# One tile in 64 of keys and values fetched row by row from SyncE, in a two-layer graph transformer

## The diff under test

SyncE fetches the last tile of each second turn's second chunk (each 64th tile) into a buffer `side`, as 128 transfers of one row, whose row numbers it reads into registers from `side_r`. ScalarE copies the tile to its place in `kv_e`. GpSimd leaves that tile out. The loops take two pairs of chunks a turn, with one pair behind them. The row numbers are written to HBM in the preparation and loaded once a turn. Some tiles that only the preparation uses are given back after it.

```diff
+SIDE_PARTS = (((0, 24), (24, 44)), ((44, 68), (68, 88)), ((88, 108), (108, 128)))
+NSIDE = NCH // 4
...
+            sp.dma_start(side_f[:], row_d.rearrange("(k u e) -> k u e", u=2 * CT, e=P)[:, 2 * CT - 1, :]).then_inc(s_sidef, 16)
...
+            sp.wait_ge(s_sidei, 1)
+            sp.dma_start(side_d, side_i[:]).then_inc(s_sidef, 16)
...
+            dve.wait_ge(s_sidef, 16)
+            dve.tensor_copy(side_i[:], side_f[:]).then_inc(s_sidei, 1)
...
+        side = sb(st, "side", [P, 2 * D])
+        side_r = sb(st, "side_r", [1, P], I32)
...
-                def pair(i, tail=False):
+                def pair(j, h, tail=False):
+                    i = j * 2 + h
                     for b in range(2):
-                        filled = TAIL if tail and b else CT
+                        filled = TAIL if tail and b else CT - 1 if h and b else CT
                         pool.wait_ge(s_idx[b], i + 1)
...
-                with pool.Fori(0, NCH // 2 - 1) as i:
-                    pair(i)
-                pair(NCH // 2 - 1, tail=True)
+                with pool.Fori(0, NCH // 4) as j:
+                    for h in range(2):
+                        pair(j, h)
+                pair(NCH // 4, 0, tail=True)
...
+                def fetch_side(j, part):
+
+                    if part == 0:
+                        sp.wait_ge(s_moved, ONE + j)
+                        sp.sem_inc(s_go[1], 1)
+                        sp.wait_ge(s_side_r, (j + 1) * 16)
+                        sp.sem_inc(s_go[1], 1)
+                    for a, b in SIDE_PARTS[part]:
+                        _, rows = nc.values_load_multi_w_load_instructions(
+                            side_r[0:1, a:b], engines=[mybir.EngineType.SP], min_val=0, max_val=N * RT - 1,
+                            skip_runtime_bounds_check_because="each is a node's number times RT plus an edge's type")
+                        for e in range(a, b):
+                            sp.dma_start(side[e:e + 1, :], table_d[ds(rows[e - a], 1), :]).then_inc(s_side_row, 16)
+                    if part == len(SIDE_PARTS) - 1:
+                        sp.wait_ge(s_side_row, 16 * P)
+                        sp.sem_clear(s_side_row)
+                        sp.sem_inc(s_side, 1)
+
+                def follow(j, h, tail=False):
+                    i = j * 2 + h
                     for b in range(2):
                         c = i * 2 + b
+                        if h + b == 0 and not tail:
+                            sp.dma_start(side_r[:], side_d[ds(i + 1, 1), :]).then_inc(s_side_r, 16)
                         sp.wait_ge(s_turn[b], ONE + i)
...
                         load_ranks(sp, c + 2, b, i + 1)
+                        if not tail and 2 * h + b < len(SIDE_PARTS):
+                            fetch_side(j, 2 * h + b)
...
                             dve.wait_ge(s_qe[b], i * 4 + q + 1)
-                            kvs(dve, b, q, i, tail)
+                            kvs(dve, b, q, j, h, tail)
+                            if h and b and q == 3:
+                                dve.wait_ge(s_moved, ONE + j + 1)
...
                         act.dma_start(out_d[ds(c, 1), :, :, :].rearrange("a j t f -> j (a t) f"), sums[:, b]).then_inc(s_out[b], 16)
+                        if h and not b:
+                            act.wait_ge(s_side, j + 1)
+                            act.wait_ge(s_pv[1][3], ONE + i)
+                            act.copy(kv_e[:, 1, CT - 1, :], side[:]).then_inc(s_moved, 1)
...
```

More of the change, by code:

```diff
@@ L86 @@
 X_AT = [min(XRING + n + 2 * max(0, min(n - NK // 3 - 1, 6)), NS) for n in range(NS + 1)]
-assert 0 < TAIL <= CT
+assert 0 < TAIL <= CT and NCH % 4 == 2
 assert NK % SG == 0 and NK % EB == 0 and SG * NT <= P and ET % GT == 0 and FULL == P - 1 and CT * H == P and NS % GP == 0
@@ L106, in program @@
     slow_d = dram("slow_d", (NCH,), I32)
+    side_d = dram("side_d", (NCH // 2, P), I32)
     cont_d = dram("cont_d", (ET,))
@@ L132, in program @@
     ident = sb(whole, "ident", [P, P])
-    before = sb(whole, "before", [P, P])
     lane = sb(whole, "lane", [P, P])
-    lane_bf = sb(whole, "lane_bf", [P, P], BF16)
     part = sb(whole, "part", [P, 1])
     spread = sb(whole, "spread", [CT, P])
-    ones = sb(whole, "ones", [P, P])
-    zero_bf = sb(whole, "zero_bf", [P, P], BF16)
     local_c = sb(whole, "local_c", [P, ET + CT])
@@ L254, in program @@
     pre = ExitStack()
+    before = sb(pre, "before", [P, P])
+    ones = sb(pre, "ones", [P, P])
+    zero_bf = sb(pre, "zero_bf", [P, P], BF16)
     types = sb(pre, "types", [SG * NT, SC], I32)
@@ L311, in program @@
     tile_n = sb(pre, "tile_n", [NK, P])
+    side_f = sb(pre, "side_f", [NCH // 2, P])
+    side_i = sb(pre, "side_i", [NCH // 2, P], I32)
     high_n = sb(pre, "high_n", [P, NS], I32)
@@ L332, in program @@
         s_halves = prep_sem("p3_halves")
+        s_sidef, s_sidei = prep_sem("p3_sidef"), prep_sem("p3_sidei")
         @block.gpsimd
@@ L409, in _ @@
             sp.wait_ge(s_base, 64)
+            sp.wait_ge(s_sidef, 32)
         @block.vector
@@ L466, in _ @@
             dve.tensor_copy(block_t[:], block_ps[0:1, 0:NB])
-            dve.tensor_copy(lane_bf[:], lane[:])
             dve.tensor_scalar(spread[:], iota_hp[0:CT, :], part[0:CT, :], -BIG, ALU.is_equal, ALU.mult)
@@ L1230, in program @@
             s_kv = [[sem(f"e_kv{b}{q}") for q in range(4)] for b in range(2)]
+            s_side_r, s_side_row, s_side, s_moved = (sem("e_" + n) for n in ("side_r", "side_row", "side", "moved"))
             spare = lambda b, q: QT - len(range(q * QT, min((q + 1) * QT, TAIL))) if b else 0
+            aside = lambda b, q: 1 if b and q == 3 else 0
             s_pv = [[sem(f"e_pv{b}{q}", table_sems) for q in range(4)] for b in range(2)]
@@ L1243, in _ @@
             def _(pool):
-                for s in (*s_turn, *s_used, *s_endsd, *s_sumc, *(s for quarters in s_pv for s in quarters)):
+                for s in (s_moved, *s_turn, *s_used, *s_endsd, *s_sumc, *(s for quarters in s_pv for s in quarters)):
                     pool.sem_inc(s, ONE)
@@ L1278, in _, with kvs @@
                 pool.tensor_scalar(sel, sel, 0.0, None, ALU.is_equal).then_inc(s_sel, 1)
-            def kvs(eng, b, q, i, tail=False):
-                before = l * (NCH // 2 * QT - spare(b, q)) + (i + 1) * QT - (spare(b, q) if tail else 0)
-                eng.wait_ge(s_kv[b][q], before * 16)
+            def kvs(eng, b, q, j, h, tail):
+                past = l * (NCH // 2 * QT - spare(b, q) - NSIDE * aside(b, q))
+                now = (h + 1) * QT - h * aside(b, q) - (spare(b, q) if tail else 0)
+                eng.wait_ge(s_kv[b][q], j * ((2 * QT - aside(b, q)) * 16) + (past + now) * 16)
             def load_ranks(sp, c, b, i, first=False):
@@ L1309, in _ @@
                     sp.wait_ge(s_blank, 1)
-                def follow(i):
+                def fetch_side(j, part):
[16 more added lines that the diff above has]
+                    i = j * 2 + h
                     for b in range(2):
                         c = i * 2 + b
+                        if h + b == 0 and not tail:
+                            sp.dma_start(side_r[:], side_d[ds(i + 1, 1), :]).then_inc(s_side_r, 16)
                         sp.wait_ge(s_turn[b], ONE + i)
@@ L1318, in follow @@
                         load_ranks(sp, c + 2, b, i + 1)
-                begin = 0 if l else BESIDE
+                        if not tail and 2 * h + b < len(SIDE_PARTS):
+                            fetch_side(j, 2 * h + b)
+                begin = 0 if l else BESIDE // 2
                 if not l:
@@ L1324, in _ @@
                     x_parts = h_sb[:].rearrange("p k d -> p (k d)").rearrange("p (a f) -> p a f", a=BESIDE)
[L1325 to L1330, removed]
+                    with sp.Fori(0, BESIDE // 2) as j:
+                        for h in range(2):
+                            i = j * 2 + h
+                            follow(j, h)
+                            sp.dma_start(late_rows[ds(i, 1), :, :, :].rearrange("a t j f -> t (a j) f"),
+                                         blank[:].unsqueeze(1).broadcast_to([GT, P // BESIDE, REC])).then_inc(s_filled, 16)
+                            sp.dma_start(x_rows[ds(i, 1), :, :].rearrange("a p f -> p (a f)"),
+                                         x_parts[:, ds(i, 1), :].rearrange("p a f -> p (a f)")).then_inc(s_x, 16)
                     sp.wait_ge(s_filled, 16 * BESIDE)
-                with sp.Fori(begin, NCH // 2) as i:
-                    follow(i)
+                with sp.Fori(begin, NCH // 4) as j:
+                    for h in range(2):
+                        follow(j, h)
+                follow(NCH // 4, 0, tail=True)
                 for b in range(2):
@@ L1417, in pair @@
                         spread_ranks(dve, c + 2, b, i + 1)
-                with dve.Fori(0, NCH // 2 - 1) as i:
-                    pair(i)
-                pair(NCH // 2 - 1, tail=True)
+                with dve.Fori(0, NCH // 4) as j:
```

(26 more changed lines are left out.)

## The program it belongs to

```python
k, q, v = (typed_linear(x, ntype, W).reshape(n, H, HS) for W in (Wk, Wq, Wv))
kT = einsum('nhd,htdo->nhto', k, Watt)          # keys for each edge type
vT = einsum('nhd,htdo->nhto', v, Wmsg)
kw = kT[src, :, etype]                          # one row for each edge
m  = vT[src, :, etype]
a  = einsum('ehd,ehd->eh', kw, q[dst]) * pri[:, etype].T / sqrt(HS)
att = edge_softmax(a, dst, n)
hag = segment_sum((m * att[:, :, None]).reshape(-1, D), dst, n)
h = silu(typed_linear(hag, ntype, Wa))
h = layernorm(h * alpha + x * (1 - alpha)) * g + b
```

## Where the time went without the edit

| what | value |
|---|---|
| median of 3 runs | 5567.42 us (5563.8 to 5568.87) |
| profiled execution, own time / span | 5567.07 us / 5565.3 us |
| busy: PE, DVE, ACT, POOL | 69%, 65%, 29%, 68% of the span |
| edge stage of layer 1, about 780 to 2600 us: POOL, DVE, PE busy | 1376.67, 1248.12, 1210.08 of 1820 us |
| edge stage of layer 2, about 3420 to 5280 us: POOL, DVE, PE busy | 1406.74, 1276.59, 1250.62 of 1860 us |
| share of DMA time in these stages | 0.71 and 0.69 |

### One profiled run, no edit

How to read it: one execution, slowest core, us unless ns; L and a number is a source line. 1 busy time by engine, 2 the same in 40 slices (tenths; PEclk the granted TensorE clock), 3 DMA queues, 4 the chain that set the end, 5 groups by cost and what they waited for, 6 DMA issues and landing times. The chain is left out here.

```text
span 5565.3 us, 75157 instructions
## 1 busy us (share of the span) xinstructions
PE 3833.0 (69%) x19201; PEld 2843.1 (51%) x19202; DVE 3629.2 (65%) x6617; ACT 1616.1 (29%) x4029; POOL 3759.9 (68%) x3901
## 2 busy tenths in 40 slices
PE   1888866666666666666599896666666666666655
PEld 1333346555555555555433334555555655555544
DVE  3555566666666666666566666676666666666667
ACT  0555521111111111111366662111111111111137
POOL 5556467777777777777533336777777777777766
PEclk8888977777777777777689887777777777777766
DMA  8999957777667767667588995666767777666651
GB/s 133 366 380 397 405 156 210 209 207 210 194 193 191 193 192 193 193 192 192 143 348 358 384 379 183 188 192 187 195 191 190 192 191 190 192 190 192 192 146 39
DMA packets 420884, 1233.52 MB, mean 222 GB/s; under 512 B 163296, under 2 KB 232797, under 8 KB 370386
## 3 DMA queue, kind: packets, MB, share of 16 engines
q0 software_dynamic: 200464, 847.76, 47.2%
q1 hardware_dynamic: 131846, 156.05, 14.1%
q10 hardware_dynamic: 88292, 226.98, 10.8%
HBM read 571.93 MB, written 730.34 MB: 234 GB/s over the span
## 5 line engine op out<-in xcount | busy, mean ns | idle before, releaser
L1262 POOL DMA_INDIRECT kv_e<-table_d,row_s x1563 | 1479.3, 946 | 487.7 <-issue 483.7
L1262 POOL DMA_INDIRECT kv_e_<-table_d,row_s_ x1563 | 1479.1, 946 | 483.2 <-issue 475.5
L1506 PE MATMUL sum_ps<-pv,to_rank 128*128 128x136 f32 x3136 | 617.6, 376 | 132.1 <-DVE pv L1413 132.1
L1506 PE MATMUL sum_ps_<-pv_,to_rank_ 128*128 128x136 f32 x3136 | 615.0, 375 | 131.8 <-DVE pv_ L1413 131.8
L1506 PEld LDWEIGHTS sum_ps<-pv,to_rank 128*128 128x128 f32 x3136 | 585.8, 276 | 172.9 <-issue 166.4
L1506 PEld LDWEIGHTS sum_ps_<-pv_,to_rank_ 128*128 128x128 f32 x3136 | 583.7, 275 | 172.1 <-issue 165.8
L1471 PE MATMUL qe_ps_<-q_w_,of_rank_ 128*128 (+1 forms) x3168 | 530.0, 326 | 193.6 <-DVE kq_sel L1393 119.2
L1471 PE MATMUL qe_ps<-q_w,of_rank 128*128 (+1 forms) x3168 | 515.2, 322 | 176.6 <-DVE kq_sel L1393 100.1
L1471 PEld LDWEIGHTS qe_ps_<-q_w_,of_rank_ 128*128 128x128 f32 x3168 | 463.4, 228 | 253.0 <-issue 231.3
L1471 PEld LDWEIGHTS qe_ps<-q_w,of_rank 128*128 128x128 f32 x3168 | 455.2, 225 | 229.3 <-issue 203.7
L1393 DVE TENSOR_TENSOR kq_sel<-kv_e,qe_ps 128x512 f32<-128x512 f32 x392 | 267.8, 683 | 278.6 <-DMA kv_e<-table_d,row_s 278.1
(11 more groups left out here) (446 smaller groups left out, 6419.5 us busy)
## 6 DMA issues: line engine op xcount, KB each, us to landing
part_d<-arena ACTq DMA_DIRECT2D x196, 1088.0 KB, 4.9
local_b<-local_d SPq DMA_DIRECT2D x100, 512.0 KB, 5.7
local_b_<-local_d SPq DMA_DIRECT2D x100, 512.0 KB, 6.2
kv_e<-table_d,row_s POOLq DMA_INDIRECT x1563, 2.8
kv_e_<-table_d,row_s_ POOLq DMA_INDIRECT x1563, 2.8
part_d<-blank SPq DMA_DIRECT2D x16, 476.0 KB, 7.4
q_w<-q_d SPq DMA_DIRECT2D x100, 64.0 KB
q_w_<-q_d SPq DMA_DIRECT2D x100, 64.0 KB
```

The source lines that it names most:

```text
L1262: pool.indirect_dma_start(out=kv_e[:, b, t, :], out_offset=None, in_=table_d, in_offset=bass.IndirectOffsetOnAxis(ap=row_s[:, b, t:t + 1], ...
L1506: last = pe.matmul(sum_ps[:, n % SB, (t - t0) * REC:(t - t0 + 1) * REC], to_rank[:, b, t, :], pv[:, b, t, :], start=True, stop=True)
```

## Timing with the edit

The edit cost 11.2% of the run time.

The change made the kernel slower: 6192.36 us median of 4 runs (6182.68 to 6195.5) against 5566.62 us. The ratio is 1.112, 95% interval 1.1102 to 1.1137. The profiled execution has a span of 6191.0 us, 625.7 us more than before.

What follows compares the result with a forecast made beforehand. GpSimd's gathers were taken to bound the edge stages: 48 x 1.25 = 60 us saved, 5567 - 60 = 5507, with preparation and first and last turns 5515 us, range 5500 to 5760, if SyncE's 128 transfers fit a turn.

Steps and rivals of the forecast that it cites:

- the sum of SyncE's turn: SyncE's queue: row transfers, register loads and present work together 71 to 80 us a turn, against 78.75; taken to fit, barely.
- GpSimd sets the pace before the change: Edge stages: 1.25 us a gather, 80 us per four chunks; one gather less in each 64 saves 60 us.
- A late SyncE is forgiven as long as its sum over a turn fits: SyncE's queue: loads of ranks and flags come about a chunk before they are needed, so lateness within a turn costs nothing.
- A transfer with its address from a register: SyncE's row transfers into the side tile: 0.35 to 0.42 us each, 45 to 54 us for 128.
- SyncE's present work: SyncE's queue before the change: 4.1 us a chunk, 16 us a turn, then idle.
- Six batches of register reads: SyncE's loads of row numbers into registers: 1.6 us a batch, 10 us more a turn.
- The way to the other side: Single rows cost 0.5 us, SyncE needs 90 us a turn, others wait: about 6050 us; chance of slower 0.35.

## Afterwards

### Why the prediction was wrong

The main cause: SyncE cannot send 128 row transfers and do its old work within one turn. It needs 93.0 us for four chunks, where GpSimd needed 80.0 before the change; 24 turns in each of two layers, 48 x 13.0 = 624 us, and the measured loss is 626 us. With the same rows fetched but never waited for, and all tiles gathered by GpSimd again, the kernel still took 6162.9 us: SyncE's other deliveries come late, and TensorE waited 20.0 us a turn for flags. With half the transfers for the same bytes it took 5504.2 us.

The step of the prediction that failed is the sum of SyncE's turn, 71 to 80 us: it measured 93.0. Of the 13 us above the upper end, 8.4 are SyncE's old work, 3.2 the row transfers and 1.4 the reads of row numbers.

- *GpSimd sets the pace before the change, 1.25 us a gather, and one gather in 64 is worth 60 us.* Right. Where SyncE had room, the kernels took 5504.2 and 5500.9 us against 5564.7, 60 and 64 us less. The longer loops, the hand-over by ScalarE and the preparation cost nothing that shows.
- *A late SyncE is forgiven as long as its sum over a turn fits.* Right: with 64 transfers SyncE works 69 of 78.8 us, in bursts, and nothing is lost.
- *A transfer with its address from a register costs 0.35 to 0.42 us, 128 of them 45 to 54 us.* Too small, though not by much: they took 57.2 us, 0.447 each, 3.2 us above the upper end. Of the instruction itself the trace after shows 225 ns in the median (lines 1341 and, for the register reads, 1337, in the views of one line: ns least, median, most):

```profile
L1341 SPq FUSED_REGOPS  x3025: 37/37/47, 3717.1 to 5899.7; - x190
L1341 SPq MOVE side_<-table_d x3025: 29/29/29, 3717.1 to 5899.8; - x190
L1341 SPq DMA_DIRECT2D side_<-table_d x3025: 224/225/1185, 3717.2 to 5899.8; - x190
```
```profile
L1337 SPq TENSOR_LOAD <-side_r_ x142: 1208/1452/3602, 3715.6 to 5891.4; - x142
```

  Each transfer is three instructions, 37 + 29 + 225 ns, with a gap behind each: 0.41 us from start to start in an undisturbed run of them, inside the forecast's price, and 0.447 in the mean, as some transfers take up to 1185 ns. Of a turn's 57.2 us, 33.0 are the transfers' own instructions, 8.5 the two register instructions, 15.7 the gaps. The prediction had read a duration (0.35 us) and half of a merged row of two issues (0.84 / 2 = 0.42). But such a row ends with the second instruction. In the kernel before, the two flag transfers last 0.33 us each and start at 4009.93 and 4010.45 us: 0.51 us apart. Priced by that distance, 128 transfers come to 66 us and the turn to 92, and the forecast would have been slower by far; but 66 is 9 us more than the rows took, for a row's instruction is the shorter one (0.225 us), so that sum would have come near 93.0 partly by luck. On the profile's window for such a transfer, the Trainium skill (Perfetto Trace Analysis, "DMA Instruction — HWDGE (DVE, Sync)") says that it runs from the moment the semaphores are satisfied until the sequencer is free for the next instruction. The trace agrees: the register instructions and gaps around it, 0.18 of 0.41 us, stand outside the row's duration.
- *SyncE's present work is 4.1 us a chunk, 16 us a turn.* This term was mis-sized the most. It is right for the kernel before: there SyncE waits for TensorE 63.7 of each 80.0 us (1353.7 us from 3500 to 5200 us), which leaves 16.3. But it was taken over unchanged into the new loop, where everything beside the transfers and the reads of row numbers takes 24.4 us a turn (93.0 - 57.2 - 11.4). The parts that grew most: the gaps around the branch back of the longer loop, 3.4 us instead of 0.9; the eight flag issues, 4.0 us instead of 2.7; the wait for the last rows, 1.3 us; the single register reads, 3.0 instead of 2.2 us.
- *Six batches of register reads, 10 us.* About right: 11.4 us with the gaps ahead of them.
- *The sum, 71 to 80 against 78.75, fits.* Its own upper end did not fit, and nothing was set aside for what the new loop adds. 93.0 was measured. Either of the two larger misses would have sufficed: with the old work at 16 us the turn would be 85 us, with the transfers at 54 us 90 (estimates from the terms above), both over GpSimd's 80.
- *The way to the other side: 0.5 us a transfer, 90 us a turn, ScalarE and the vector engine wait for the 64th tile, about 6050 us.* The outcome is on this side, 93.0 us and 6192 us, and that SyncE's turn sets the pace was right. That the number came so near is partly luck: it had the transfers too dear (64 us for 57.2) and the old work too cheap (16 for 24.4). And the wait for the 64th tile is not needed for it: without that wait 96% of the loss remained, with TensorE waiting for flags. The forecast gave this way 0.35; the range ended at 5760, although any turn over 80 us costs 48 us for each microsecond.

### What to carry to other kernels

Price a queue's work by the distance from one start to the next in a run of the same kind and size, register instructions and gaps included, not by the duration in a row, and look at where a merged row ends. Do not take an engine's old work over unchanged into a new loop: here 16 us became 24. When work moves from the engine that sets the pace to an idle one, add up the idle one's whole turn: below the pace it cost nothing here (25 and 69 us gave the same time within 0.06%), above it each microsecond counted in every turn. Where that sum lay near the limit, the number of transfers decided: half of them for the same bytes turned a loss of 626 us into a gain of 60. That kernel fetched the table's next row in place of every second row that the model needs, so it shows the price of the transfers and not a way to save them.

### What the runs showed of the hardware

With loops that grew from two to four chunks the cores load instructions while the loops run. In one turn after the change, 93 us, the view of the queues (queue, packets, MB, share) has

```profile
q14 instruction: 10, 0.08, 0.5%
```

where the same view of 80 us before has no such row, and the page counts 527 such packets over the span against 231. SyncE's first instruction behind the branch back waits 2.9 us (4169.80 to 4172.69 us), and two such packets start in that time; before, the wait was 0.2 us. The unrolled transfers are not needed for it: with the tile fetched by one transfer SyncE executes 106 instructions a turn instead of 495, there are still 6 packets in a turn, and the wait is 5.3 us in the median. The Trainium skill (Advanced Engine Details and Errata, "ISA Cache") states a cache of 32 KB with two lines of 256 instructions. No run here shows that size: both counts of executed instructions are below the two lines' 512 and both loops wait, but each chunk's code also holds a branch that is skipped, which the counts leave out.

SyncE's read of 20 to 24 registers at once takes 1.45 us in the median, and up to 3.6 us behind a run of transfers. With 112 transfers in place of 128 these reads, with the gaps ahead of them, took 3.2 us a turn more, for a reason that no run here shows.
